# Four transposing loads moved to later steps, and the weight slices of wq and wo read from plain arrays

## The diff under test

The four transposing loads start at steps 140, 154, 170 and 187 in place of 101, 117, 133 and 149, and each is stored 8 steps later in place of 10. The slices of the projections are loaded at (among others) steps 96, 102, 110, 118, 126, 136, 151, 162, 166, 181, 183, 197 and 205. The weights wq and wo lie in plain rows: a slice of them is read as 16 runs of 256 float32 values (1,024 bytes, 512 as bfloat16) for each of the 128 partitions, where it was one run of 4,096 values for each partition. wk, wv and all else stay.

```diff
-TURN_AT = 101
+TURN_AT = (140, 154, 170, 187)
...
-    wq_in = dt("wq", [8, 128, 4096], F32, kind="ExternalInput").ap()
+    wq_in = dt("wq", [128, 16, D], F32, kind="ExternalInput").ap()
...
-    wo_in = dt("wo", [8, 128, 4096], F32, kind="ExternalInput").ap()
+    wo_in = dt("wo", [128, 16, D], F32, kind="ExternalInput").ap()
...
-            for i in range(4):
-                if n == TURN_AT + 16 * i:
-                    turn_rows(i)
-                if n == TURN_AT + 16 * i + 10:
-                    store_turned(i)
+            if n in TURN_AT:
+                turn_rows(TURN_AT.index(n))
+            if n - 8 in TURN_AT:
+                store_turned(TURN_AT.index(n - 8))
...
-            src = {"V": wv_in, "K": wk_in, "Q": wq_in, "O": wo_in}[kind][j]
+            if kind in "VK":
+                out, src = wslot[slot_of(n)], {"V": wv_in, "K": wk_in}[kind][j]
+            else:
+                out = wslot[slot_of(n)].rearrange("p (k n) -> p k n", n=256)
+                src = {"Q": wq_in, "O": wo_in}[kind][:, :, 256 * j:256 * (j + 1)]
             if slot_before(n) is not None:
                 gp.wait_ge(tile_done, LAST_USER[slot_before(n)] + 1)
-            gp.dma_start(out=wslot[slot_of(n)], in_=src
+            gp.dma_start(out=out, in_=src
                          ).then_inc(slice_landed[slot_of(n)], 16)
...
-    wq_st = column_slices(wq)
+    wq_st = np.ascontiguousarray(wq.reshape(16, 128, D).transpose(1, 0, 2))
...
-    wo_st = column_slices(wo)
+    wo_st = np.ascontiguousarray(wo.reshape(16, 128, D).transpose(1, 0, 2))
```

## What the kernel has to compute

```python
xn = _layernorm(x)
s = attn(xn)      # rms norm; q, k, v = xn@wq, xn@wk, xn@wv (2048 -> 16, 4, 4 heads of 128);
                  # rotary; banded softmax, window 512; out @ wo (2048 x 2048)
g = _silu(ffn(xn))  # down(silu(gate(xn)) * up(xn)), 2048 -> 8192 -> 2048, int8 weights
return x + s * g
```

## The kernel as it stood

| what | before |
|---|---|
| time, median of 3 runs | 3330.51 us (3329.25 to 3516.57) |
| the profiled execution's own time | 3314.89 us |
| its span, core 7 (the slowest) | 3313.3 us |
| span of cores 4, 3, 6, 0 | 3284.8, 3287.0, 3287.4, 3288.7 us |
| span of cores 5, 2, 1 | 3293.3, 3310.5, 3311.0 us |
| TensorE busy | 3181.8 us (96%) |
| TensorE busy between 430 and 500 us: core 4, core 7 | 70.00, 52.09 us |
| granted TensorE clock between 430 and 500 us: core 4, core 7 | 1.00, 0.88 |
| idle time of TensorE before the projections' matmuls that read `wring` | 8.7 us in all |

### Profiler output for the unedited kernel

The page is one execution under the profiler, slowest core; times in us unless marked ns, Lnnn a source line. Parts: engine busy times, 40 slices in busy tenths (PEclk is TensorE's granted clock), DMA queues, the critical chain, the costliest instruction groups (busy, mean ns, idle before and its releaser), DMA issues.

```text
span 3313.3 us, 54616 instructions; the slowest of 8 cores (3284.8 to 3313.3 us)
## 1 busy us (share of the span) xinstructions
PE 3181.8 (96%) x17536; PEld 1576.7 (48%) x17536; DVE 2290.0 (69%) x3379; ACT 956.3 (29%) x1690; POOL 620.6 (19%) x558
## 2 busy tenths in 40 slices
PE   4988879999999999999999999999999999999997
PEld 3555555556544444444444444444444444444443
DVE  5488757777567665776666677788656766766677
ACT  3577767777311111110110111122111101101111
POOL 2555412111000000003002101223100030021026
PEclk8999989999999999999999999999999999999999
DMA  8544396335552232225224325677422252243257
GB/s 226 127 108 114 86 94 150 84 71 135 126 169 82 89 129 101 89 87 187 83 90 153 127 90 160 253 248 259 160 102 89 88 183 86 90 153 127 90 184 286
DMA packets 116128, 443.70 MB, mean 134 GB/s; under 512 B 57872, under 2 KB 58128, under 8 KB 66576
## 3 DMA queue, kind: packets, MB, share of 16 engines
q0 software_dynamic: 35088, 247.51, 24.2%
q1 hardware_dynamic: 80768, 192.70, 19.1%
HBM read 285.02 MB, written 83.89 MB: 111 GB/s over the span
## 4 chain that ended last, share of the span: by engine, by line
PE 88%; issue 3%; DVE 2%; ACT 2%; DMA 2%; POOL 1%; another core or an unknown queue 0%; DVEq 0%; POOLq 0%; ACTq 0%; SPq 0%
PE bk L706 71%; PE pj L616 10%; PE ptp L651 2%; PE pv L669 2%; DMA x<-x 2%; PE scw L635 1%; PE pj L607 1%; ACT pt L1302 1%; DMA acc<-acc_scr 1%; PE pje L616 1%; PE pje L607 0%; DVE sc L917 0%; ACT p L1295 0%; PE scw L641 0%; PE scw L640 0%
## 5 line engine op out<-in xcount | busy, mean ns | idle before, releaser
L706 PE MATMUL bk<-xb,wqd 128*128 128x512 bf16 x3072 | 704.5, 379 | 0.0
L1376 ACT ACTIVATE dh<-bk 128x512 f32<-128x512 f32 x200 | 119.3, 596 | 1330.3 <-PE bk L706 1330.3
L706 PE MATMUL bk<-xb,wp 128*128 128x512 bf16 x2048 | 483.8, 379 | 0.0
L706 PEld LDWEIGHTS bk<-xb,wqd 128*128 128x128 bf16 x3072 | 300.6, 98 | 362.4
L706 PE MATMUL bk<-xb,wr 128*128 128x512 bf16 x2048 | 464.2, 379 | 0.0
L616 PE MATMUL pj<-xn2T,wring 128*128 128x512 bf16 x1728 | 412.7, 383 | 1.2 <-DVE t L888 1.2
L706 PE MATMUL bk<-fb,wqd 128*128 128x512 bf16 x1536 | 354.0, 380 | 5.9 <-DVE acc L1095 5.9
L706 PEld LDWEIGHTS bk<-xb,wr 128*128 128x128 bf16 x2048 | 200.4, 98 | 241.7
L706 PEld LDWEIGHTS bk<-xb,wp 128*128 128x128 bf16 x2048 | 200.4, 98 | 241.6
L1757 POOL DMA_DIRECT2D wr<-wgu x128 | 68.6, 536 | 1312.5 <-PE bk L706 1298.3
L917 DVE TENSOR_REDUCE sc<-scw 128x1 f32<-128x640 f32 x256 | 209.3, 818 | 142.2 <-PE scw L641 141.4
(11 more groups left out here) (123 smaller groups left out, 3773.4 us busy)
## 6 DMA issues: line engine op xcount, KB each, us to landing
wr<-wgu POOLq DMA_DIRECT2D x128, 1024.0 KB, 5.0
wr<-wd POOLq DMA_DIRECT2D x64, 1024.0 KB, 5.1
acc_scr<-acc SPq DMA_DIRECT2D x32, 1024.0 KB, 4.4
acc<-acc_scr SPq DMA_DIRECT2D x32, 1024.0 KB, 8.7
wring<-wq POOLq DMA_DIRECT2D x16, 1024.0 KB, 10.5
y<-acc SPq DMA_DIRECT2D x16, 1024.0 KB, 4.4
x<-x SPq DMA_DIRECT2D x14, 1024.0 KB, 7.2
xn_scr<-xn SPq DMA_DIRECT2D x16, 512.0 KB, 5.8
```

The lines of the kernel that those rows point to most:

```text
L706: ins = pe.matmul(ps[:], left[:, k, :], right(u, blk, k), start=(start and k == 0), stop=(k == 7), skip_group_check=True)
L1376: s.activation(dh[u % 3][:, 0, :], x_bank(u)[:], AF.Copy, bias=0.0, scale=1.0).then_inc(x1_done, 1)
```

## Measured

About level: a run takes 0.31% less time than it did.

| what | before | after |
|---|---|---|
| median of 17 runs of each, run side by side | 3340.53 us | 3321.98 us |
| ratio, after to before | | 0.9969, 95% interval 0.9955 to 0.9982 |
| slowest core of a die, median of the undisturbed dies | 3319.4 us (34 dies) | 3312.9 us (23 dies) |
| span of the profiled execution | 3313.3 us (core 7) | 3314.9 us (core 0) |
| its fastest cores | 3284.8 to 3288.7 us | 3287.1 to 3290.9 us |

The before of the third row is from the runs beside the first four experiments, where the executions that the ratios keep had a median of 3331.4 us. The change is a gain of 0.3%, about 10 us.

The account below looks back on a forecast made before the run. TensorE, busy for 96% of the span, was taken to bound the kernel. From the median, 3330.5 - 20.8 + 5 = about 3315 us; from the profiled 3314.9, 3299; forecast 3309 us, between them, range 3285 to 3338.

Parts of the forecast that it names:

- That the stop goes: Attention steps: moving the first transposing load to a gap without slice starts removes TensorE standstills of 16.91 and 3.87 us.
- What that is worth, 20.8 us: Disturbed cores in the attention steps: 16.91 + 3.87 = 20.8 us saved, and a few us of lower clock.
- That the feed-forward part is untouched: Feed-forward part, after the attention steps: claimed untouched by the change.
- What the short packets cost on the path: Slices in the attention steps: a few may be late by some us, put at 5 us on the path.
- the shortest lead of a slice: Slice loads in the attention steps: at the shortest, 8 steps, 21 us.
- a landing of 20 to 25 us: Slices in short packets: each lands in about 20 to 25 us in place of 10.5.
- The 0 to 3 us for the wq slice at the start of the attention steps: Q slice that opens the attention steps: 0 to 3 us of cost.
- The price of a packet: Hardware queue: 0.125 us a packet, so a slice of 2,048 packets keeps 16 DMA engines for 16 us.
- The rival way to be slower: Four gaps: small packets hold one transposing load in each, costing 62 us, 3393 us; slower by over 2% given 0.04.
- The forecast's base: Whole kernel: median 3330.5 us gives about 3315, profiled 3314.9 us gives 3299; forecast set between them at 3309 us.

Follow-up runs that it names:

- the first four experiments: Before with only the loads moved, 3300.89 us; full change with loads moved back, 3312.8, with wo whole, 3299.5, with fourth transposing load at step 191, 3312.9.

## Review

### Why the gain was half of what was forecast

The main cause: wo in short packets (16 runs of 256 values for each partition) makes two of its slices land too late for TensorE on four of the eight cores, 17.1 to 19.7 and 30.4 to 35.6 us after their issue. With wo alone put back into one run for each partition, the kernel took 3299.5 us where the full change took 3317.6; with wq alone put back it stayed at 3318.5.

- **That the stop goes: right.** The forecast was that moving the transposing load takes away a stop of TensorE of 16.91 us and one of 3.87 us on the lagging cores. After, TensorE is busy for all of the 70 us in which it was busy for 52.09.
- **What that is worth, 20.8 us: too low for the time of the slowest of eight cores.** The slowest core of a die at full clock took 3319.4 us before and 3298.9 with the move alone (medians), 20.5 us less. But whole executions of before had a median of 3331.4 us, and the one with the move alone took 3300.9, those with wo whole 3299.5: some 30 us. The 20.8 us were read from one execution, a favourable one.
- **That the feed-forward part is untouched: right.** It took 2440.6 us on the slowest core before and 2441.4 after.
- **What the short packets cost on the path: 5 us forecast, 18 measured, and this is the step that failed.** The forecast took the shortest lead of a slice to be 8 steps, 21 us, and a landing of 20 to 25 us. The landing was about right where it mattered: 19.71 us for the first late slice. The lead was not: that slice is loaded when step 181 is done and read at step 186, and TensorE was ready for it 8.8 us after its issue, so it came 10.9 us late. Before, it landed in 8.0 to 8.7 us, with 1 us to spare at most. The last slice, with a lead of 23 us, came 7.4 us late. That is 18.3 us of wait on core 0, and the granted clock was 0.60 for 6 us behind the first. With wo alone put back the kernel was 18 us faster (16 us by the slowest core of a die, 3297.4 against 3312.9). The 0 to 3 us for the wq slice at the start of the attention steps did not show: no wait for a wq slice stands in the trace of after.
- **The price of a packet was too high, and the landing was taken as one for all slices.** The forecast took 0.125 us a packet from the hardware queue, which also carries transposing loads and stores, and so 16 us of the engines for each slice. Measured were 2.8 us a slice more. The landing of wq slices rose from 9.8 to 12.2 us on core 4, not to 20 or 25, but that of wo slices from 9.2 to 18.1 us. A landing in company decides, not the mean: the last slice was issued while three other loads of 1 MB were under way and took 30.37 us. With two of these issued behind it, it landed in 17.4 us and the kernel took 3307.3 us.
- **The rival way to be slower, that short packets hold up one transposing load in each gap as the first was: it did not come.** No transposing load of after stopped TensorE. At step 187 the load did slow down, from 11.4 to 15.7 us with the move alone to 17.8 to 22.6 us. At step 101 it went the other way: with the packets changed and nothing moved, it took 23.36 us in place of 64.21, the stop was gone, and the kernel ran at 0.9943 of before. The two parts of the change therefore each remove the same stop, and their gains do not add: by the slowest core of a die the move alone brings 20.5 us, the packets alone 8.7 (3310.7), both together 6.5 (3312.9).
- **The forecast's base.** Its own sum from the timed median was 3315 us; it then leaned to the profiled execution, 3314.9 us, which was a favourable one: the executions of before that the ratios keep took 3318.6 to 3341.4 us beside the first four experiments. 3315 would have been nearer to 3321.98. That the miss is no larger is luck: the gain was put some 10 us too low and the price 13 us too low, and the two errors offset each other in part.

The rival cause, that the fourth transposing load at its new step holds up the two slices issued just ahead whatever their layout, falls as the main cause: with the move alone it meets the same slices and the wait is 1.3 to 2.3 us on the lagging cores. It has a part once wo is in short packets: with it started four steps later, the slice landed in 14.2 to 16.2 us in place of 17.1 to 19.7. The rest is the packets: with the packets alone, where no transposing load was near, the slice landed in 13.1 to 15.6 us on the five lagging cores and came 4.3 to 6.8 us late.

Open: why TensorE itself stood still for 16.91 us before. No semaphore holds it in the trace; that it goes when the transposing load is moved, and also when its neighbours' packets are shortened, points to a meeting of the two, but not to the way in which it stops TensorE. Open too is why only the lagging cores are hit: in the full change the same slice, in the same short packets and beside the same transposing load, landed in 9.7 to 10.5 us on cores 1, 2 and 5.

### What to carry to other kernels

Price a load's layout by its landing where it has the least lead and the most company in its queue, not by the median over all issues: the same short packets were free for wq and cost 18 us for wo. Read the lead from the trace, as the time from the issue to the first instruction that reads the data, and not from the plan of steps: it was 8.8 us where 21 was assumed, and the load of before landed in 8.0 to 8.7. Look at what stands ahead of a tight load in the same queue; two loads not needed for 80 us (issued at 784.78, first read at 866.5), issued ahead of the last slice, cost 8 to 10 us. When two parts of a change aim at one stop, time each alone.

### What was not expected of the hardware

- On lagging cores a transposing load's time changed with the packets of what ran beside it: at step 101 47.5 to 64.2 us beside whole slices (64.21 on core 7) and 21.1 to 24.2 beside short ones; at step 187 the other way, up to 15.7 us beside whole slices and up to 22.6 beside short ones. The layout alone does not set it: on the cores of before that had no stop, the first took 13.4 to 16.0 us beside the same whole slices.
- The lagging cores come in a pattern. In the profiled executions the stop fell on cores 1, 2 and 7, on core 5 in small part, and on none of 0, 3, 4 and 6; after the change the late slices fell on 0, 3, 4 and 7, and on 6 with 4.3 us. Mostly it is one of cores 0 and 1, one of 2 and 3, and so on, and the one whose attention steps begin later, by 2 to 3 us as a rule (160.7 against 157.8 us for cores 7 and 6 before). It is not always so: after the change core 7 lagged and core 6 began later (161.4 against 158.8 us), and in some executions both cores of a pair lagged. What the two share was not tested.
